# Mixing plain values with the values stationary, and projecting the result in a product of its own

**Trace summary.** The page is one execution under the profiler, slowest core; times in us unless marked ns, Lnnn a source line. Parts: engine busy times, 40 slices in busy tenths (PEclk is TensorE's granted clock), DMA queues, the critical chain, the costliest instruction groups (busy, mean ns, idle before and its releaser), DMA issues. The chain is left out here.

```text
span 619.3 us, 17200 instructions
## 1 busy us (share of the span) xinstructions
PE 558.4 (90%) x6186; PEld 464.0 (75%) x6186; DVE 492.6 (80%) x1452; ACT 399.3 (64%) x830; POOL 351.5 (57%) x365
## 2 busy tenths in 40 slices
PE   4769999999989999999989999899999999899680
PEld 3458967788678977799678977789677887689470
DVE  5777398987889798987889788877989877786745
ACT  5626767566947868567856769369675769447252
POOL 4775156852597346962587446954568525864205
PEclk9969999999999999999999999999999999999795
DMA  8054014412153032522144031420244210540101
GB/s 252 10 182 122 1 35 137 105 39 74 31 168 108 2 101 75 146 58 63 42 146 130 1 103 50 139 89 18 86 137 107 36 49 23 162 115 2 34 0 34
DMA packets 47487, 49.66 MB, mean 80 GB/s; under 512 B 5952, under 2 KB 30528, under 8 KB 47296
## 3 DMA queue, kind: packets, MB, share of 16 engines
q1 hardware_dynamic: 47424, 48.75, 27.7%
HBM read 44.27 MB, written 4.46 MB: 79 GB/s over the span
## 5 line engine op out<-in xcount | busy, mean ns | idle before, releaser
L668 ACT ACTIVATE act_sq<-u 128x512 f32<-128x512 f32 x128 | 76.1, 624 | 107.0 <-DVE u L916 81.1
L477 PEld LDWEIGHTS bank_y<-late,act_sq 128*128 128x128 f32 x1024 | 124.1, 191 | 5.3
L1233 POOL TENSOR_TENSOR kF<-kF,tot 128x256 f32<-128x256 f32 x96 | 92.1, 980 | 60.5 <-PE bank_c L454 33.2
L477 PE MATMUL bank_y<-late,act_sq 128*128 128x128 f32 x1024 | 124.5, 275 | 0.0
L907 DVE TENSOR_TENSOR rF<-rF,tot 128x512 f32<-128x512 f32 x96 | 86.5, 934 | 16.4 <-PE bank_c L454 12.2
L916 DVE SCALAR_TENSOR_TENSOR u<-bank_h,cw_b 128x512 f32<-128x512 f32 x128 | 83.5, 682 | 18.9 <-PE bank_h L470 18.5
L1203 POOL TENSOR_TENSOR rs<-ve,minus_half 128x4 f32<-128x4 f32 x32 | 32.6, 1018 | 54.3 <-DVE ve L875 53.5
L468 PE MATMUL bank_h<-xnT_hi,w_hi 128*128 128x512 f32 x128 | 59.0, 461 | 3.7 <-DVE att L1079 2.6
L1304 POOL TENSOR_TENSOR o_out<-att,x 128x512 f32<-128x512 f32 x16 | 20.8, 1300 | 64.3 <-DVE att L1101 64.3
L469 PE MATMUL bank_h<-xnT_hi,w_lo 128*128 128x512 f32 x128 | 51.3, 400 | 0.0
L470 PE MATMUL bank_h<-xnT_lo,w_hi 128*128 128x512 f32 x128 | 51.2, 400 | 0.0
(11 more groups left out here) (160 smaller groups left out, 1356.8 us busy)
## 6 DMA issues: line engine op xcount, KB each, us to landing
cw_b<-cw_rows SPq DMA_DIRECT2D x128, 256.0 KB, 4.4
x_in<-x SPq DMA_DIRECT2D x16, 256.0 KB, 3.2
x_res<-x SPq DMA_DIRECT2D x16, 256.0 KB, 3.2
out<-o_out SPq DMA_DIRECT2D x16, 256.0 KB, 2.2
late<-in_late SPq DMA_DIRECT2D x1, 1024.0 KB, 8.7
cw_rows<-rootT SPq DMA_DIRECT2D x64, 4.0 KB, 1.4
vw<-in_w SPq DMA_DIRECT2D x1, 512.0 KB, 7.2
early<-in_early SPq DMA_DIRECT2D x1, 483.5 KB, 6.5
```

Of the source, the lines that this page charges most:

```text
L477: last = mm(at("moe", g)[:, j * P:(j + 1) * P], act_sq[g][:, j * P:(j + 1) * P], w2[:, e, :], start=(e == 0 and j == 0), stop=(e == E - 1) ...
L668: af(act_sq[g][:], u[g][:], ACT.Square).then_inc(done["act_sq"][g], 1)
L1233: tt(left, left, pairs(g, l)[:, :, 1:2].to_broadcast([P, G // (2 * half), half]), ALU.mult).then_inc(done["kF_level"][g], 1)
```

**Timings so far.**

- median of 3 runs: 619.93 us (619.06 to 620.98)
- profiled execution: its own time, its span: 621.18 us, 619.3 us
- TensorE (PE) busy: 558.4 us, 90%
- VectorE (DVE) busy: 492.6 us, 80%
- ScalarE (ACT) busy: 399.3 us, 64%
- GpSimd (POOL) busy: 351.5 us, 57%
- TensorE busy in 204 to 276 us, in 276 to 348 us: 69.74 us, 69.76 us of 72
- mean granted TensorE clock: 0.972

**Task.**

```python
xn = layernorm(x)                      # of layer 0
z = layernorm(xn) * ln_g + ln_b
w, k, v, r = sigmoid(z @ Wx @ Ww + bw), z @ Wk, z @ Wv, sigmoid(z @ Wr)   # split in 2 heads of 64
def step(state, inp):                  # over the 256 tokens, per head
    kt, vt, wt, rt = inp
    state = (1.0 - wt)[..., None] * state + kt[..., None] * vt[..., None, :]
    return state, jnp.einsum('bhd,bhde->bhe', rt, state)
s = outs.reshape(B, T, C) @ Wo
x = x + s * silu(moe_ffn(xn))          # 8 experts, the best 2 of each token
# layer 1: layernorm, linear attention (16 heads of 8) with its layernorm, times silu(shifted ffn), added
```

**Patch.** The stationary matrix of the mix is now the plain values of one head (128 source tokens x 64 features), the moving one is the scores (128 source tokens x 128 target tokens), and the output is yT, features x tokens, head 0 in rows 0 to 63 and head 1 in rows 64 to 127 of the bank. ScalarE copies yT to SBUF, and a product with Wo of four tiles gives y. The product Wv Wo at the start and the second bank of values are gone. On TensorE the mixes of both lanes go ahead of the next turn's transposes, and the projections stand behind them. On ScalarE the two yT copies come between the expert sigmoids and the drains of the next turn's front. w1 gets a tile of its own.

```diff
 FILLS = {
-    "c0": ["xnT", "route", "decay", "r", "vw_hi", "level0", "level2", "level4", "level6"],
-    "c1": ["znT", "k", "vw_lo", "diag", "level1", "level3", "level5", "level7"],
-    "h": [f"h{e}" for e in range(E)] + ["y", "q", "kv_hi", "ffn_r", "ffn_v", "ctx_hi"],
+    "c0": ["xnT", "route", "decay", "r", "level0", "level2", "level4", "level6"],
+    "c1": ["znT", "k", "v", "diag", "level1", "level3", "level5", "level7"],
+    "h": [f"h{e}" for e in range(E)] + ["yT", "y", "q", "kv_hi", "ffn_r", "ffn_v", "ctx_hi"],
...
             pe.wait_ge(early_loaded, 16)
-            mm(bank["h"][1][:, 0:P], WT["WxT"][:], WT["Ww"][:], start=True, stop=True)
-            for h in range(NH):
-                rows = slice(h * HS, (h + 1) * HS)
-                last = mm(bank["y" if h else "h"][0][:, 0:P], WT["WvT0"][rows, :], WT["Wo"][rows, :],
-                          start=True, stop=True)
-            last.then_inc(prep_mm, 1)
+            mm(bank["h"][1][:, 0:P], WT["WxT"][:], WT["Ww"][:], start=True, stop=True).then_inc(prep_mm, 1)
...
             def mix(i, g):

-                writable(pe, i, g, "y")
+                writable(pe, i, g, "yT")
                 drained(pe, i, g, "level7")
                 for j in range(TILES):
-                    o = at("y", g)[:, j * P:(j + 1) * P]
-                    parts = [(a_diag[g][:, j, h, :], vw[g][:, j, h * P:(h + 1) * P]) for h in range(NH)]
-                    if j % CH:
-                        parts += [(a_off[g][:, j // CH, h, :], vw[g][:, j - 1, h * P:(h + 1) * P])
-                                  for h in range(NH)]
-                    for n, (s, v) in enumerate(parts):
-                        last = mm(o, s, v, start=(n == 0), stop=(n == len(parts) - 1))
-                fills(last, g, "y")
+                    for h in range(NH):
+                        e = slice(h * HS, (h + 1) * HS)
+                        last = mm(at("yT", g)[e, j * P:(j + 1) * P], v0[g][:, j, e], a_diag[g][:, j, h, :],
+                                  start=True, stop=(j % CH == 0), skip_group_check=True)
+                    for h in range(NH if j % CH else 0):
+                        e = slice(h * HS, (h + 1) * HS)
+                        last = mm(at("yT", g)[e, j * P:(j + 1) * P], v0[g][:, j - 1, e],
+                                  a_off[g][:, j // CH, h, :], start=False, stop=True, skip_group_check=True)
+                fills(last, g, "yT")
+
+            def mixed(i, g):
+
+                drained(pe, i, g, "yT")
+                token_product(i, g, "y", yT[g], WT["Wo"][:], range(TILES), P)
...
             def front_values(i):

                 for g in both:
-                    for m, name in enumerate(("vw_lo", "vw_hi")):
-                        token_product(i, g, name, znT[g], w_vo[:], (2 * m, 2 * m + 1), NH * P)
+                    token_product(i, g, "v", znT[g], WT["Wv0"][:], range(TILES), P)
...
                     for g in both:
                         expert_out(i, g, n)
+                for g in both:
+                    mix(i, g)
                 if next_front:
                     front_turned(i + 1)
                 for g in both:
-                    mix(i, g)
+                    mixed(i, g)
...
             def front_values(i, g):
-                drain(i, g, "vw_lo", vw[g][:, 0:2, :].rearrange("p j n -> p (j n)"), ACT.Copy)
-                drain(i, g, "vw_hi", vw[g][:, 2:4, :].rearrange("p j n -> p (j n)"), ACT.Copy)
+                drain(i, g, "v", v0[g][:].rearrange("p j n -> p (j n)"), ACT.Copy)
+
+            def mixed(i):
+                for g in both:
+                    drain(i, g, "yT", yT[g][:], ACT.Copy)
...
             def turn(i, last_out=True):
                 main(i, True, last_out)
+                mixed(i)
                 front_first(i + 1)
```

More of the change, by code:

```diff
@@ L62 @@
 WHERE = {name: (bank, n + 1) for bank, names in FILLS.items() for n, name in enumerate(names)}
-EARLY = {"WxT": P, "Ww": P, "WvT0": P, "Wo": P, "ident": P, "Wk0": P, "Wr0": P, "routerT": Q,
+EARLY = {"WxT": P, "Ww": P, "Wv0": P, "Wo": P, "ident": P, "Wk0": P, "Wr0": P, "routerT": Q,
          "head_cols": Q, "ln_g": 1, "ln_b": 1, "bw": 1, "bq": 1, "pad_bias": 1, "mu_r": 1, "mu_k": 1}
@@ L138, in build @@
         w_decay = sb("w_decay", [P, P])
-        w_vo = sb("w_vo", [P, NH * P])
         rest_r, rest_k = sb("rest_r", [P, 1]), sb("rest_k", [P, 1])
@@ L169, in build @@
         a_off = lanes("a_off", [P, SEQ, NH, P])
-        vw = lanes("vw", [P, TILES, NH * P])
-        w1 = vw[1][:].rearrange("p j n -> p (j n)")
+        v0 = lanes("v0", [P, TILES, P])
+        yT = lanes("yT", [P, G])
+        w1_tile = sb("w1_tile", [P, E * W])
+        w1 = w1_tile[:]
         probsT = sb("probsT", [P, LANES, P])
@@ L610, in _ @@
             front_turned(0)
-            pe.wait_ge(prep_done, 4)
+            pe.wait_ge(prep_done, 2)
             front_products(0)
@@ L804, in _ @@
             nc.scalar.copy(w_decay[:], bank["h"][1][:, 0:P]).then_inc(prep_done, 1)
-            nc.scalar.copy(w_vo[:, 0:P], bank["h"][0][:, 0:P]).then_inc(prep_done, 1)
-            nc.scalar.copy(w_vo[:, P:2 * P], bank["y"][0][:, 0:P]).then_inc(prep_done, 1)
-            act.wait_ge(prep_done, 4)
+            act.wait_ge(prep_done, 2)
             act.wait_ge(pool_set, 1)
@@ L834, in _ @@
             main(TURNS - 1, False)
+            mixed(TURNS - 1)
             tail_start(TURNS - 1)
@@ L1121, in _ @@
             last.then_inc(dve_set, 1)
-            dve.wait_ge(prep_done, 4)
+            dve.wait_ge(prep_done, 2)
             for g in both:
@@ L1355, in layout @@
     parts = {
-        "WxT": a["L0_attn_Wx"].T, "Ww": a["L0_attn_Ww"], "WvT0": a["L0_attn_Wv"].T, "Wo": a["L0_attn_Wo"],
+        "WxT": a["L0_attn_Wx"].T, "Ww": a["L0_attn_Ww"], "Wv0": a["L0_attn_Wv"], "Wo": a["L0_attn_Wo"],
         "Wk0": a["L0_attn_Wk"], "Wr0": a["L0_attn_Wr"],
```

**Estimate beforehand.** TensorE was taken to bound the kernel, 558.4 of 619.3 us busy, losing about 21 us of work. Shorter values less the xn1 wait leave 0.7 us per turn, some 5 us over seven turns: 615 us, range 605 to 622.

**After the run.** The edit cost 4.9% of the run time.

The changed kernel takes 651.35 us (median of 4, 649.64 to 652.19) against 620.45 us before on the same chip: ratio 1.0493, 95% interval 1.0476 to 1.0510. It is 31 us slower, where 615 us was forecast.

What follows compares the result with a forecast made beforehand.

Steps and rivals of the forecast that it cites:

- 615 us: Whole kernel: predicted time, range 605 to 622 us; chances faster 0.70, same 0.14, slower 0.16.
- TensorE bounds the kernel and loses about 21 us of work: TensorE, all eight turns: busy 558.4 of 619.3 us; mix 26 us less, values 12 us less, projection adds 16.9 us.
- The mix: TensorE, 384 instructions over eight turns: from 53.3 us to 27 us, about 70 ns for two halves.
- The projection: TensorE, over all eight turns: new work that adds 16.9 us.
- The values: TensorE, over all eight turns: from 28.9 us to about 16.9 us, 128 x 132 ns, 12 us less.
- The chain on VectorE starts 1.3 us later: VectorE, x1 to normalise: both mixes, a ScalarE drain and next turn's transposes now precede lane 0's projection, ending about 291.1.
- The remark that lane 0's y used to be ready early: Before the change, lane 0's y was ready early and VectorE began x1 at 289.87.
- TensorE waits about 0.7 us in front of the transposes of xn1: TensorE at the xn1 transposes: about 0.7 us wait, where the earlier mix is given back.
- The strongest way to the other side: Mix on TensorE: heads do not overlap, 139 ns each, chain starts about 3.5 us later, kernel about 633 us.
- the forecast one of some 5 us: Shorter values, 1.5 us per turn less the xn1 wait: 0.7 us per turn, some 5 us for seven turns.

Runs made afterwards that it cites:

- one caught piece of four: Changed kernel with TensorE's order altered to transposes of lane 0, projection of lane 0, transposes of lane 1, projection of lane 1: 615.8 us, ratio 0.9914.

**Why the prediction was wrong.**

**The main cause.** The kernel is slower because lane 1's normalise on VectorE now runs at the same time as four products on GpSimd (r x k and r x decay of both lanes), and VectorE is held up by them: each of the four pieces lasts 1.3 us, about one GpSimd product, instead of 0.34 us. Eight pieces take 6.19 us instead of 2.36 us, TensorE stands 4.4 us for them in each turn, and behind that wait its clock is granted at 0.53 for 3.5 us, so that the values take 3.54 us instead of 1.95 us. With one wait added, so that GpSimd starts those products only behind the normalise, the changed kernel took 615.0 us instead of 651.35 us, 0.989 of the kernel before (621.78 us on that occasion). And the old kernel, with its lane 1 normalise merely held 1.6 us until these products were about to start, took 658.86 us in one run, beside 621.78 us.

The Trainium skill states this under "SBUF — State Buffer", section "Who interferes with whom": VectorE and GpSimd share a port pair that whichever issues first holds for its whole instruction, and the other is blocked if it is a VectorE tensor_scalar in a two-port mode, or a VectorE instruction with two SBUF inputs against a GpSimd one that reads SBUF. The traces agree with the blocking: the blocked pieces are tensor_scalar, each began 0.04 to 0.06 us behind a product and took 1.29 to 1.30 us. That the port pair is what they wait for, and which mode they run in, no run here shows. The same shows in a small VectorE instruction with two inputs (min/median/max ns of the kernel before, then of the kernel after):

```profile
L937 DVE TENSOR_TENSOR share<-top,den x8: 174/758/760, 19.6 to 516.2; 128x16 f32<-128x16 f32 x8
```

```profile
L943 DVE TENSOR_TENSOR share<-top,den x8: 174/176/176, 19.6 to 545.4; 128x16 f32<-128x16 f32 x8
```

Before, this product of 16 columns fell beside r x decay and took 758 ns. In the changed kernel it comes after GpSimd's products and takes 176 ns. So the collision was in the old profile, on instructions that TensorE did not wait for; the change moved it to the one that it waits for.

**The steps of the prediction, one by one.**

- *TensorE bounds the kernel and loses about 21 us of work.* Right in kind: the two heads in the two halves of the output overlap. The mix was put at 27 us and measured 32.2 us, 84 ns per instruction instead of 139 ns; from first to last, both lanes take 2.76 us where they took 5.5 us. The Trainium skill, under "TensorEngine Tiling (Array Packing)", section "Theoretical Speedup", gives up to a factor of 2 for such halves, and that spacing agrees. The projection was put at 16.9 us and measured 15.7 us. The values, also put at 16.9 us, measured 26.1 us, but 15.6 us once the collision was taken away: the price was right and the clock behind the wait was missed. Over the whole kernel without the collision, TensorE has 13.8 us less to do, not 21 us.
- *The chain on VectorE starts 1.3 us later.* Right: counted from the last expert products on TensorE, x1 begins at 7.54 us instead of 6.42 us, 1.1 us later. The remark that lane 0's y used to be ready early does not hold: its mix ended at about 289.83, and x1 began at 289.87. The sum does not use it.
- *So TensorE waits about 0.7 us in front of the transposes of xn1, in each turn.* This is the step that failed. The forecast moved the chain as a block, with the normalise's old length of 2.36 us, and left out what GpSimd does beside it. The old trace shows GpSimd's side:

```profile
296.11 1.03 POOL L1203 TENSOR_TENSOR rs<-ve,minus_half 128x4 f32<-128x4 f32 x1 [1.99 <-DVE ve L875]
...
298.85 2.52 POOL L1251 TENSOR_TENSOR rk<-r_sig,kF 128x512 f32<-128x512 f32 x2 [1.70 <-ACT r_sig L661]
```

  In each turn GpSimd computes rs, which lane 1's normalise waits for, and its next instruction is r x k. Before, GpSimd stood idle 1.70 us between the two, because ScalarE had not yet written r. In that pause the normalise ran and ended at 298.30, 0.55 us ahead of r x k. The change makes rs 1.1 us later, with the chain, and r about 0.7 us earlier, with TensorE's shorter work. Together that uses up the pause:

```profile
309.95 1.03 POOL L1209 TENSOR_TENSOR rs<-ve,minus_half 128x4 f32<-128x4 f32 x1 [1.99 <-DVE ve L881]
...
310.96 2.49 POOL L1257 TENSOR_TENSOR rk<-r_sig,kF 128x512 f32<-128x512 f32 x2
```

  Now r x k follows rs without a pause, and all four pieces of lane 1's normalise, which the same rs releases, run beside the products. From the start of the normalise to that of the products it was 2.91 us, and is 1.18 us. The wait is 4.4 us per turn for lane 1, not 0.7 us. Without the collision it is 0.6 us.
- *The strongest way to the other side is that the heads do not overlap.* The sign came out on that side, for another reason: they do overlap. The collision was not among the ways that were weighed.
- *615 us.* The changed kernel without the collision took 615.0 us, against 621.78 us before. The gain of 6.8 us is near the forecast one of some 5 us (1.5 us less 0.7 us per turn is 0.8 us, and not the 0.7 us that was written; seven turns make 5.6 us). That the totals meet so closely is in part luck, because TensorE's saved work was put at 21 us and measured 13.8 us. The span fell by 6.0 us of that; the other 7.8 us became idle time, 4.7 us of it longer waiting for xn (10.7 beside 6.0 us), which is about the forecast 0.7 us in each of seven turns.

**What to carry to other kernels.**

When a change moves a chain on VectorE by a microsecond, look in the old trace at what GpSimd does just behind it, and how much room there is: an instruction's duration is not its own if it can meet one of GpSimd's. Instructions of one shape whose durations have two sizes (174 and 758 ns here) mark such pairs before any change is made. If they must meet, hold back the one that nobody waits for, even at the price of a wait: here 1.5 us of holding GpSimd back gained 5 us per turn. And look for instructions that one result releases on two engines: here rs lets the normalise start on VectorE and, once r is no longer late, the products on GpSimd.

**What the runs showed of the hardware that was not expected.**

- VectorE was held up by whole instructions. It got one 0.3 us piece through for each GpSimd product of 1.26 us, while GpSimd's own products were not slowed (r x k: median 1,264 ns beside 1,282 ns before). The normalise, split into four short instructions per lane, so waited out four GpSimd instructions. How it would be with one long instruction was not tried.
- In the changed kernel 4.4 us without a matmul were followed by a granted clock of 0.53 over 3.5 us, and in the old kernel with its normalise held, 3.4 us by 0.65 over 4.8 us; the values behind took some 1.5 us more. Waits of 0.97 us and 0.59 us were followed by 1.00, and by values at their usual 1.95 us.
- A small shift decides. With one caught piece of four the kernel is 0.9% faster than the one before, with four 4.9% slower, and the two differ by 0.8 us in where the products fall.
